# H in eight chunks, half of them in the first layer's stage; paired expert lists; W2's parts side by side

### What is the reference?

```
x = x + attn(layernorm(x))          # softmax over squared distances of q, 16 heads
x = x + xattn(layernorm(x), ctx)    # q k^T / 8, softmax over 64 keys, (att @ v) @ Wo
route_vals, routes = top_k(softmax(xf @ Ws + bs).T, 256)     # per expert
h = gelu(einsum('ekd,edf->ekf', xf[routes], W1) + b1)        # 256 -> 1024
out = (einsum('ekf,efd->ekd', h, W2) + b2) * route_vals
x = x + zeros.at[routes].add(out)
```

### What does the change do?

H is laid out by chunk, [P, NC, 2, CB, D], with the first attention's tensors over it in the order in which they fall free; W2 likewise, so that an expert's W2_hi and W2_lo chunk lie side by side. H's chunks 0 to 3 are computed in part one, between KV, G and the block products, and 4 to 7 one beside each of the first four steps. H's four 64x64 products of a chunk and head pair are placed crosswise for odd batches, and for those the two heads of a pair of probabilities are stored in the opposite order. The first row tile is normalised, transposed and split in part one. The list products of experts 2 to 7 are made in pairs: a one-hot matrix of 64 slots for each of two experts, values in quarters, and a matmul that swaps the halves of the partitions. W2's product takes both parts in one 512-column product for all experts but the last, and VectorE adds the two halves. The search reads its trial values from PSUM. The gating weights' mean is subtracted on GpSimd. Lists 1 and 2 are made later, and two more unread matmuls stand before the first expert.

```diff
-        (H_hi, H_lo), attn, (W2_hi, W2_lo), (_, W2_raw) = overlay(
-            [("H_hi", [P, CB, NC, D], F32R), ("H_lo", [P, CB, NC, D], F32R)],
-            [("xn1", [P, T, D], F32), ("xnT", [P, MC, T, P], F32), ("q", [P, 2, T, D], F32),
...
+        (H,), attn, (W2,), (W2_in,) = overlay(
+            [("H", [P, NC, 2, CB, D], F32R)],
...
+            [("W2", [P, FC, 2, 4, D], F32R)],
+            [("W2_in", [P, FC, 2, 4, D], F32)])
+        (Wq, xn1, xnT, sq, dif0, wqa, owT, MTs, dist, bias_raw, b1_raw, outb_bc, q, dif1, acc, Nw, Wk) = attn
+        H_hi, H_lo = (H[:, :, part].rearrange("p c b d -> p b c d") for part in range(2))
+        W2_hi, W2_lo, W2_raw = (w.rearrange("p f e d -> p e f d") for w in (W2[:, :, 0], W2[:, :, 1], W2_in[:, :, 1]))
...
-        turns += KV_turns(3) + block_turns("M", 2) + G_turns(3) + KV_turns(4) + block_turns("y", 2) + G_turns(4)
-        turns += KV_turns(5) + block_turns("M", 3) + G_turns(5) + KV_turns(6) + block_turns("y", 3)
-        turns += KV_turns(7) + G_turns(6) + G_turns(7)
+        turns += KV_turns(3) + H_turns(0) + block_turns("M", 2) + KV_turns(4) + block_turns("y", 2) + G_turns(3)
+        turns += H_turns(1) + KV_turns(5) + G_turns(4) + block_turns("M", 3) + H_turns(2) + KV_turns(6)
+        turns += block_turns("y", 3) + G_turns(5) + H_turns(3) + KV_turns(7) + G_turns(6) + G_turns(7)
...
             weights_of(3)
+            H_high = act_H(act)
             KV_evac(3)
+            H_high(0)
             mixT_evac(2)
+            KV_evac(4)
             G_evac(3)
-            KV_evac(4)
+            H_high(1)
+            KV_evac(5)
             G_evac(4)
-            KV_evac(5)
             mixT_evac(3)
+            H_high(2)
+            KV_evac(6)
             G_evac(5)
-            KV_evac(6)
+            H_high(3)
+            rows2(act, 0)
             KV_evac(7)
+            xT_high(act, 0, banks[7])
+            rows2(act, 1)
             G_evac(6)
             G_evac(7)
...
             weigh(3)
+            H_low = dve_H(dve)
             low_parts(2)
+            H_low(0)
             statistics2(0)
             dve.wait_ge(consts_ready, 1)
             v.memset(masks[:, 0:1], ((1 << NBITS) - 1) ^ ((1 << LOW_BITS) - 1))
@@ -689,16 +712,17 @@
             add_residual(2)
             scale(3)
             low_parts(3)
-            dve.wait_ge(cols_ready, 3)
-            v.tensor_tensor(ws_sb[:], ws_sb[:], gate_mean[:].unsqueeze(1).to_broadcast([P, MC, E]),
-                            ALU.subtract).then_inc(gate_ready, 1)
+            H_low(1)
             statistics2(1)
             low_parts(4)
+            H_low(2)
             statistics2(2)
+            add_residual(3)
             low_parts(5)
-            add_residual(3)
+            H_low(3)
+            statistics2(3)
+            xT_low(dve, 0, banks[7])
             low_parts(6)
-            statistics2(3)
...
             G_product(2)
+            H_product = pe_H(pe)
             KV_product(3)
+            H_product(0)
             mix_transpose(2)
-            G_product(3)
             KV_product(4)
             y_product(2)
+            G_product(3)
+            H_product(1)
+            KV_product(5)
             G_product(4)
-            KV_product(5)
             mix_transpose(3)
-            G_product(5)
+            H_product(2)
             KV_product(6)
             y_product(3)
+            G_product(5)
+            H_product(3)
             KV_product(7)
+            row_transposes(pe, 0, banks[7]).then_inc(T_full, 1)
             G_product(6)
             G_product(7)
...
-        def run_steps(step, H_chunk=None, H_before=H_BEFORE):
+        H_BEFORE = ((4,), (5,), (6,), (7,))
+        H_BEFORE_ACT, H_BEFORE_EXP = ((4,), (5,), (), ()), {-2: 6, -1: 7}
+        H_BEFORE_LOW, H_AFTER_MAX = ((4,), (5,), (6,), ()), {-1: 7}
+
+        def run_steps(step, H_chunk, H_before=H_BEFORE):
 
             for nth, k in enumerate(STEPS):
-                for c in H_before[nth] if H_chunk and k in H_STEPS else ():
-                    H_chunk(c)
+                if k in H_STEPS:
+                    for c in H_before[nth]:
+                        H_chunk(c)
...
+                if c == EARLY_H:
+                    pe.wait_ge(xT_ready, 1)
                 pe.wait_ge(V_ready, c + 1)
-                for m in range(2):
-                    ps = bank_free(f"H{c}{m}")
-                    for b in (2 * m, 2 * m + 1):
-                        for rows in (slice(0, DK), slice(DK, P)):
-                            mm = t.matmul(ps[rows, (b % 2) * D:(b % 2 + 1) * D], V_T[rows, c, b], Wo[rows, c],
-                                          start=True, stop=True)
-                    filled(mm, f"H{c}{m}")
+                ps = [bank_free(f"H{c}{m}") for m in range(2)]
+                for b in range(CB):
+                    for h in range(2):
+                        rows, keys = head_rows(h), head_rows(h ^ b % 2)
+                        mm = t.matmul(ps[b % 2][keys, (b // 2) * D:(b // 2 + 1) * D], V_T[rows, c, b], Wo[rows, c],
+                                      start=True, stop=True)
+                    if b >= CB - 2:
+                        filled(mm, f"H{c}{b % 2}")
             return H_chunk
 
         def act_H(act):
@@ -896,7 +936,7 @@
...
+        def row_transposes(pe, n, ps):
+
+            pe.wait_ge(xn2_ready, n + 1)
+            wait(pe, xT_ready, n)
+            for m in range(MC):
+                mm = nc.tensor.transpose(ps[:, m * P:(m + 1) * P], xn2[:, n % 2, m * P:(m + 1) * P], ident[:])
+            return mm
+
+        def rows2(act, n):
+
+            if n < 2:
+                nc.scalar.activation(xn2[:, n, D - 1:D], one_col[:, n:n + 1], ACT.Copy)
+            if n < NJ:
+                act.wait_ge(rstd2_ready, n + 1)
+            wait(act, T_full, n - 1)
+            nc.scalar.activation(xn2[:, n % 2, 0:D - 1], X[:, n, 0:D - 1], ACT.Identity, bias=nmean[:, n:n + 1],
+                                 scale=rstd[:, n:n + 1]).then_inc(xn2_ready, 1)
+
+        def xT_high(act, n, ps):
+
+            act.wait_ge(T_full, n + 1)
+            wait(act, scores_full, n - 1)
+            nc.scalar.activation(xT_hi[:, n % 2], v3(ps[:, 0:D], MC), ACT.Copy).then_inc(xT_hi_ready, 1)
+
+        def xT_low(dve, n, ps):
+
+            dve.wait_ge(xT_hi_ready, n + 1)
+            nc.vector.tensor_tensor(xT_lo[:, n % 2], v3(ps[:, 0:D], MC), raw(xT_hi[:, n % 2]),
+                                    ALU.subtract).then_inc(xT_ready, 1)
+
...
+                if k in H_STEPS and k.n in H_AFTER_MAX:
+                    H_chunk(H_AFTER_MAX[k.n])
...
-                                                     in1=trials_f[:, r, b:b + 1].to_broadcast([P, P]), op0=ALU.subtract,
+                                                     in1=trials[:, r, b:b + 1].to_broadcast([P, P]), op0=ALU.subtract,
...
+        def split_vals_by_quarter(order):
 
             v = nc.vector
-            halves = [v3(banks[1][:, (h + 1) * P:(h + 2) * P], E) for h in range(NH)]
-            v.tensor_scalar(halves[0][:, a:b], second[:, a:b], 0.5, None, ALU.is_lt)
-            order(v.tensor_scalar(halves[1][:, a:b], second[:, a:b], 0.5, None, ALU.is_ge))
-            for h in range(NH):
-                v.tensor_tensor(vals_h[:, a:b, :, h], vals[:, a:b],
-                                halves[h][:, a:b].unsqueeze(3).to_broadcast([P, b - a, NT, NV]), ALU.mult)
+            n = (E - SINGLE) * NT
+            flat = lambda ap: ap.rearrange("p e i -> p (e i)")
+            posT, q = banks[0][:, SINGLE * NT:SINGLE * NT + n], flat(quarter[:])
+            masks4 = v3(banks[1][:, P:P + n * NQ], n)
+            order(v.tensor_scalar(q, posT, SLOTS + 0.5, None, ALU.is_ge))
+            for bound in (2, 3):
...
+                    if l < SINGLE:
+                        o, values = banks[5][:, 0:NH * NV], vals_h[:, l, i].rearrange("p h v -> p (h v)")
+                    else:
+                        o = v3(banks[5][:, 0:2 * NQ * NV], 2)
+                        values = vals_q[:, first:first + 2, i].rearrange("p e q v -> p e (q v)")
+                    mm = t.matmul(o, onehot[:, l % 2, :, i], values, start=i == 0, stop=i == NT - 1)
                 mm.then_inc(list_full, 1)
+
+            def swap_halves(l):
+                pe.wait_ge(pair_ready, l - SINGLE + 1)
+                t.matmul(banks[5][:, SWAPPED], swap[:], pair_sb[:], start=True, stop=True).then_inc(pair_swapped, 1)
 
...
-            list_of(FIRST_LISTS[0])
-            list_of(FIRST_LISTS[1])
+            list_of(0)
 
             for _ in range(UNREAD):
                 t.matmul(banks[2][:, 0:P], ident[:], ident[:], start=True, stop=True)
             transposes(EXPERTS[0])
-            list_of(FIRST_LISTS[2])
+            list_of(1)
             for k in EXPERTS:
...
+                            list_of(SINGLE)
+                        if (e == 0 and f == FC - 1) or (e in (1, 3) and f == FC // 2 - 1):
```

(99 more changed lines are left out.)

134 lines of the change are left out of this document (77 added, 57 removed).

### Where does the old version spend its time?

One profiled execution on the slowest core, in us unless ns is written; L12 is line 12 of the kernel. 1 busy time (PEld: TensorE's weight loads), 2 busy tenths in 40 slices (PEclk: granted clock), 3 DMA queues, 4 the chain that ended last, 5 costly groups with the idle time before them and its releaser, 6 DMA issues.

```text
span 365.5 us, 6473 instructions
## 1 busy us (share of the span) xinstructions
PE 321.0 (88%) x2350; PEld 290.6 (79%) x2350; DVE 286.6 (78%) x637; ACT 189.5 (52%) x374; POOL 195.7 (54%) x248
## 2 busy tenths in 40 slices
PE   7989998899979999999999991126999999999991
PEld 7877886675559999999999881116999999999991
DVE  3888888858777888888888778778578699689860
ACT  2677655446464457657764643682417546652230
POOL 3778789723042537888788764605224515543222
PEclk9999999999989999999999996555999999999997
DMA  8950000000000135143331537301158757611222
GB/s 251 382 208 1 2 0 2 0 0 3 0 2 0 38 121 165 39 145 97 105 130 57 159 103 230 116 1 43 45 165 240 184 204 190 173 20 40 30 30 29
DMA packets 24047, 34.29 MB, mean 94 GB/s; under 512 B 1784, under 2 KB 20560, under 8 KB 23888
## 3 DMA queue, kind: packets, MB, share of 16 engines
q1 hardware_dynamic: 20112, 29.36, 24.6%
q0 software_dynamic: 3072, 4.20, 6.5%
q10 hardware_dynamic: 832, 0.32, 0.4%
HBM read 27.58 MB, written 6.29 MB: 93 GB/s over the span
## 4 chain that ended last, share of the span: by engine, by line
PE 73%; DVE 13%; POOL 6%; ACT 4%; issue 2%; POOLq 0%; DVEq 0%; ACTq 0%
PE bank L929 13%; PE bank L931 13%; PE bank L930 13%; PE bank L939 4%; PE q_banks L929 4%; PE q_banks L930 4%; PE q_banks L931 4%; DVE flags_all L1419 2%; PE bank L1593 2%; PE bank L778 2%; PE q_banks L723 2%; PE bank L741 2%; PE bank L757 2%; POOL acc L410 1%; PE bank L957 1%
## 5 line engine op out<-in xcount | busy, mean ns | idle before, releaser
L1718 POOL DMA_INDIRECT out_x<-ybuf,idx x16 | 26.0, 1628 | 59.8 <-DVE ybuf L1738 57.7
L1137 POOL TENSOR_TENSOR prob<-prob,rsum 128x1024 f32<-128x1024 f32 x15 | 28.6, 1905 | 17.3 <-DVE rsum L1245 17.3
L929 PE MATMUL bank<-W_hi,h_hi 128*128 128x256 f32 x128 | 37.2, 291 | 0.0
L929 PE MATMUL bank<-H_hi,PT_hi 128*128 128x256 f32 x128 | 36.5, 285 | 0.1
L931 PE MATMUL bank<-H_hi,PT_lo 128*128 128x256 f32 x128 | 36.3, 283 | 0.0
L930 PE MATMUL bank<-H_lo,PT_hi 128*128 128x256 f32 x128 | 36.2, 283 | 0.0
L931 PE MATMUL bank<-W_hi,h_lo 128*128 128x256 f32 x128 | 36.2, 283 | 0.0
L930 PE MATMUL bank<-W_lo,h_hi 128*128 128x256 f32 x128 | 36.2, 283 | 0.0
L1097 ACT ACTIVATE prob<-prob 128x1024 f32<-128x1024 f32 x16 | 16.9, 1059 | 34.7 <-DVE prob L1266 34.7
L1675 ACT ACTIVATE hbuf<-bank,b_cols 128x256 f32<-128x256 f32 x32 | 13.4, 471 | 40.1 <-PE bank L931 40.1
L1698 POOL DMA_INDIRECT xg<-xn_rows,idx x16 | 18.7, 1168 | 20.7 <-DVE idx L1766 16.4
(11 more groups left out here) (277 smaller groups left out, 1075.1 us busy)
## 6 DMA issues: line engine op xcount, KB each, us to landing
W_raw<-in_L_ffn_W SPq DMA_DIRECT2D x16, 1024.0 KB, 5.5
X<-in_x SPq DMA_DIRECT2D x4, 512.0 KB, 6.4
xn_rows<-xn SPq DMA_DIRECT2D x16, 128.0 KB, 1.7
out_x<-X SPq DMA_DIRECT2D x4, 512.0 KB, 3.7
Wq<-in_L_xattn_Wq SPq DMA_DIRECT2D x1, 1024.0 KB, 10.9
Wk<-in_L_xattn_Wk SPq DMA_DIRECT2D x1, 1024.0 KB, 13.8
Wv<-in_L_xattn_Wv SPq DMA_DIRECT2D x1, 1024.0 KB, 15.1
Wo<-in_L_xattn_Wo SPq DMA_DIRECT2D x1, 1024.0 KB, 17.1
```

Of the source, the lines that this page charges most:

```text
L929: t.matmul(out_ps, hi, rhs_hi, start=first, stop=False)
L1137: g.tensor_tensor(prob[:, s], prob[:, s], rsum[:, s].unsqueeze(2).to_broadcast([P, HX, CK]), ALU.mult).then_inc(prob_ready, 1)
L1718: g.indirect_dma_start(out_flat, bass.IndirectOffsetOnAxis(ap=idx[:, e, h:h + 1], axis=0), ybuf[:, h], None, bounds_check=last_row, oob_is ...
```

### What were the times without the change?

| | before |
|---|---|
| time, median of 3 (lowest to highest) | 365.85 us (365.81 to 367.63) |
| the profiled execution: time, span | 367.29 us, 365.5 us |
| TensorE (PE) busy, share of the span | 321.0 us, 88% |
| VectorE (DVE) busy | 286.6 us, 78% |
| ScalarE (ACT) busy | 189.5 us, 52% |
| GpSimd (POOL) busy | 195.7 us, 54% |
| mean granted clock of TensorE | 0.943 |
| part one; first steps; steady steps; search; experts (by the trace) | to about 82; to 114; to 224; to 247; to the end |

### What was predicted before the run?

Before its first steady step the kernel was taken as bound by TensorE with small gaps. 365.85 - 4.5 (H) - 1.5 (lists) - 1 (W2) = 358.9; 358.5 us predicted for the chance of more overlap, 354 to 363 for 8 in 10.

### What happened to the run time?

The kernel now needs 3.7% less time.

The changed kernel takes 352.69 us (352.46 to 354.59, four runs) where the kernel before takes 366.53 us (365.81 to 367.63): 0.9631 of it, 95% interval 0.9586 to 0.9676.

A forecast was written before the change was run, and what follows sets the result against it.

The forecast's parts named there:

- H in part one: Four H chunks leave the first steps' chain for part one; with the clock's 1.7 us back, 4.5 us gained.
- H's products over four 64x64 quadrants: H's products alternate over four quadrants; more overlap would bring up to 3 us more, counted as 0.4 us.
- lists in pairs: Between the experts' products, six lists before and four afterwards, with three small swaps: about 1.5 us gained.
- W2's parts joined: In the experts, joining two 256-column products saves 0.013 us, 112 times: 1.4 us at most, counted as 1.
- search's trial values in PSUM: The search stays within a microsecond of what it is.
- the price of H's products: Four chunks, 7.2 us of TensorE, go where 2.8 us is idle, so part one grows by about 4.4 us.
- these 1.7 us: First steps: granted clock 0.66 in 105:110 loses a third of 5 us, 1.7 us, which the change gives back.
- strongest rival: VectorE lacks room for four chunks' H_lo; part one grows 7.2 us, steps lose 3.6; about 369.5 us; slower 0.04.

### Why was the prediction wrong?

The direction was right and the size too small: 7.35 us forecast, 13.5 us measured (0.9631 of the kernel before). By parts, each measured alone in the kernel before or taken out of the changed one:

| part | forecast | measured |
|---|---|---|
| H in part one, products as fast as before, clock back; first row ahead at nothing | 4.5 us | about 4.9 us (9.1 less 4.2, so 2.6 to 7.2) |
| H's products over four 64x64 quadrants | 0.4 us, as a chance | 4.2 us (2.4 to 6.0) |
| GpSimd's last W_lo behind the last probabilities | not in the sum | 2.3 us alone, 1.9 us taken out |
| lists in pairs | 1.5 us | 1.4 us |
| W2's parts joined | 1 us | 0.3 us, not told from zero |
| search's trial values in PSUM | within 1 us | none that can be told |

The main cause of the measured gain is H's part, 9.1 us of 13.5: with it alone the kernel before took 0.9753 of its time. With the 2.3, 1.4 and 0.3 us of the others, 13.1 of the 13.5 us are accounted for.

The step that failed first is the price of H's products. The forecast took the four chunks that move into part one at 1.8 us each, with 2.8 us of idle time ready for them, so that part one would grow by about 4.4 us. It grew by 2.1 us: its last G product ends at 82.8 instead of 80.7 us. Placed crosswise, the eight products of a chunk took 1.02 us instead of 1.80. With the products put back on two quadrants a chunk took 1.87 us, part one grew by 4.5 us over the kernel before, as forecast for the old speed, and the kernel took 4.2 us more. The forecast named this overlap and its worth, up to 3 us, and then counted 0.4 us of it. The diff shows that the four products of two batches use four different quadrants; before, only two were ever in use. The Trainium skill, TensorEngine Tiling (Array Packing), sections "64×64 Mode (4 tiles)" and "Key Properties", lists these four tiles and says that they run independently; this case's traces agree, 1.02 against 1.80 us.

The second step that failed is one left out. At the end of the steps, VectorE's pass over eight columns took 2.44 us, while GpSimd ran a subtraction of 2.34 us that started 0.07 us after it. That pass stood on the chain of waits of the kernel before, and the diff held one added wait that moves GpSimd's work behind it. With the wait taken out, the pass was 2.44 us again and the kernel 1.9 us slower; added alone to the kernel before, it gave 2.3 us. The forecast had no term for it and did not ask why eight columns should take ten times their usual 0.23 us. The Trainium skill, SBUF — State Buffer, section "SBUF: two separate sides", says that VectorE and GpSimd contend on one shared port pair only, held exclusively for a whole instruction by the one that starts first, and that on VectorE's side only some kinds of pass need it. That VectorE's pass ended with GpSimd's instruction fits this; that its record starts 0.07 us earlier does not by itself, and no run here looked at the port.

That the first steps cost clock before was right in the trace: in 105:110 the granted clock was 0.66, and the step from the first to the second transposed probabilities took 8.55 us there, against 6.99 us with the clock at 1.00 in the trace of the kernel before with GpSimd's wait alone, which has the same steps. That the change gives these 1.7 us back was not. The clock was 1.00 in the first trace of the changed kernel, but 0.75 in 98:102 of its second trace, and 0.61 in the kernel before with H's part alone, which gained its 9.1 us all the same.

So it is in part luck that 4.5 us forecast stand beside about 4.9 us measured. The growth of part one was right for the old speed. The clock's 1.7 us were not the source, and the preparation of the first row in part one, to which the forecast gave no price, was worth something: with only that put back, the kernel took 3.1 us more. Part of the 3.1 us is clock again (0.66 in 85:90, where the same kernel with the row ahead has 1.00), and how the 4.9 us divide between the chunks' place and the row ahead was not run by itself and stays open.

The forecast's strongest rival, that VectorE has no room for the low parts in part one, did not come: even with the slow products part one grew by 4.5 and not by 7.2 us. It was near in the changed kernel, where most of the chain from 77.7 to 97 us is VectorE's.

The two parts of H's change do not add up. Four quadrants alone, in the old places, made the kernel before slower, 1.0063 of its time: the saved TensorE time became waits for VectorE's low parts, and the granted clock fell to 0.68, 0.53 and 0.79 in three stretches. With unread matmuls in all but the first of the gaps the clock behind them stayed at 1.00 and the time was that of the kernel before, 1.0006. In the new places, where TensorE is the limit, the same edit gives 4.2 us.

The lists came out near the forecast, 1.4 us (0.4 to 2.5) against 1.5: two of about 1 us fewer between the experts' products. The join gives 0.1 us per expert, 0.006 us per joined product and not 0.013 as worked out from the steady steps; why the distances there do not carry over was not tested.

Open is why the stretch from the first list to the second expert's rows takes 14.8 us in some executions and 16.2 to 17.3 us in others of the same code; the granted clock differs in it (0.98 then 1.00, or 0.68, 0.74 and 0.83), and filling the gap with unread matmuls did not help.

### What carries over to other kernels?

Making one engine's work shorter pays only where that engine is the chain; elsewhere it opens a gap, and on TensorE a gap can cost the clock, so the same edit was 4.2 us of gain in one place and 2 us of loss in another. Before pricing moved work, look whether its own duration changes with the move: two quadrants or four was a factor of 1.8 here. And read every piece on the serial chain that is far longer than its size allows: here a pass over eight columns took 2.4 us beside an instruction of another engine, and one wait that held that instruction back repaired it. Last, one trace does not tell what the clock does: of executions of the same code some had it whole behind a gap and some did not.

### What was not expected of the hardware?

- 64x64 fp32 products of 256 columns overlap more on four quadrants than on two: eight of them take 1.02 us, against 1.80 to 1.87 us.
- A VectorE pass on 128x8 takes 2.44 us instead of 0.23 us when a GpSimd subtraction on 128x1024 runs beside it. Not every pass does: with the wait in, a copy of 128x60 and a pass on 128x128, both written to PSUM, took 0.22 and 0.30 us beside the same subtraction.
- With four quadrants alone in the kernel before, TensorE's gaps of 2.5 and 2.7 us were followed by a granted clock of 0.68 in 85:90 and 0.53 in 105:110, and one of 2.2 us by 1.00 in 95:100. With unread matmuls in all gaps but the first, the clock was 1.00 in every stretch from 90 us on, and 0.71 behind the first.
- A gap does not settle it: behind the same gap of 2.80 us the changed kernel's code had 1.00 in one trace and 0.57 to 0.75 in others.
